# Products of 24 and 3 rows padded to 128 rows with zeros in a six-stage kernel

## The diff under test

`sel`, `wT` and the bias operand `cbr` get 128 rows. For the weights, the tile that is turned is widened from 24 to 128 columns, of which VectorE sets the last 104 to zero; the copy out of PSUM then writes 128 rows. `sel` is loaded with 104 zero rows. The bias is loaded on all partitions, split there, and each of its three parts is multiplied by a column of the identity so that it stays in one row; the sum of the three is written as fp32r. The three transfers and their semaphore go. The products that add the second biases of the first experts still read 24 rows of `wT`.

```diff
-        ones3 = sb("ones3", [PARTS, P], BF16)
+        onesr = sb("onesr", [P, P], F32R)
-        sel = sb("sel", [PARTS * E, E, P], F32R)
+        sel = sb("sel", [P, E, P], F32R)
...
-                self.wp = sb(name + "_wp", [P, cl, PARTS, E], BF16, where=where)
-                self.wT = sb(name + "_wT", [PARTS * E, cl * P], F32R, where=where)
+                self.rows = sb(name + "_rows", [P, cl, P], BF16, where=where)
+                self.wp = self.rows[:, :, 0:PARTS * E].rearrange("p c (j e) -> p c j e", e=E)
+                self.wT = sb(name + "_wT", [P, cl * P], F32R, where=where)
...
-        cb = sb_top("cb", [1, CD])
-        cbp = sb_top("cbp", [1, PARTS, CD], BF16)
-        cbr = sb_top("cbr", [PARTS, CD], BF16)
+        cb = sb_top("cb", [P, CD])
+        cbp = sb_top("cbp", [P, 2, CD], BF16)
+        cbr = sb_top("cbr", [P, CD], F32R)
...
-            sp.wait_ge(cb_ready, 1)
-            for j in range(PARTS):
-                sp.dma_start(cbr[j:j + 1, :], cbp[:, j, :]).then_inc(d_cb, 16)
...
-                    mm = pe.transpose(ps[0:PARTS * E, 6 + t, :].bitcast(BF16)[:, c % 4 * P:(c % 4 + 1) * P],
-                                      m.wp[:, c, :, :].rearrange("p j e -> p (j e)"), identb[:])
+                    mm = pe.transpose(ps[:, 6 + t, :].bitcast(BF16)[:, c % 4 * P:(c % 4 + 1) * P], m.rows[:, c, :], identb[:])
...
-                        pe.matmul(ps[:, 4 + t, :], m.b2q[:, j, :], m.wT[:, t * TT:(t + 1) * TT], start=(j == 0), stop=False)
+                        pe.matmul(ps[:, 4 + t, :], m.b2q[:, j, :], m.wT[0:PARTS * E, t * TT:(t + 1) * TT], start=(j == 0), stop=False)
...
-                        pe.wait_ge(d_cb, 16 * PARTS)
+                        pe.wait_ge(cb_ready, 1)
...
-                    pe.matmul(dst, ones3[:], cbr[:, 0:width], start=True, stop=False)
+                    pe.matmul(dst, onesr[:], cbr[:, 0:width], start=True, stop=False)
...
+                    if moe:
+                        dve.memset(moe.rows[:, :, PARTS * E:], 0.0)
...
-                act.activation(m.wT[:, t * TT:(t + 1) * TT], ps[0:PARTS * E, 6 + t, :].bitcast(BF16)[:, 0:TT], ACT.Copy)\
+                act.activation(m.wT[:, t * TT:(t + 1) * TT], ps[:, 6 + t, :].bitcast(BF16)[:, 0:TT], ACT.Copy)\
...
                 pool.tensor_copy(sel[:], self_[:])
+                pool.tensor_copy(onesr[:], ones[:])
...
-                pool.tensor_tensor(cbp[:, 2, :], cb[:], cbp[:, 1, :], ALU.subtract).then_inc(cb_ready, 1)
+                link(pool.tensor_tensor(cb[:], cb[:], cbp[:, 1, :], ALU.subtract))
+
+                link(pool.tensor_scalar(cb[:], cb[:], ident[:, 2:3], None, ALU.mult))
+                for j in range(2):
+                    link(pool.tensor_scalar(cbp[:, j, :], cbp[:, j, :], ident[:, j:j + 1], None, ALU.mult))
+                link(pool.tensor_tensor(cb[:], cb[:], cbp[:, 0, :], ALU.add))
+                pool.tensor_tensor(cbr[:], cb[:], cbp[:, 1, :], ALU.add).then_inc(cb_ready, 1)
```

More of the change, by code:

```diff
@@ L151, in build @@
         bng = sb("bng", [P, 2], where=sX)
-        self_ = sb("self", [PARTS * E, E, P], where=sX)
+        self_ = sb("self", [P, E, P], where=sX)
         sA = ExitStack()
@@ L415, in build @@
             "wl_out", "b2_ready"))
-        xr_ready, xrh_done, xrl_done, lead_ready, wk_ready, wkh_ready, wkl_ready, cb_ready, d_cb = (sem(n) for n in (
-            "xr_ready", "xrh_done", "xrl_done", "lead_ready", "wk_ready", "wkh_ready", "wkl_ready", "cb_ready", "d_cb"))
+        xr_ready, xrh_done, xrl_done, lead_ready, wk_ready, wkh_ready, wkl_ready, cb_ready = (sem(n) for n in (
+            "xr_ready", "xrh_done", "xrl_done", "lead_ready", "wk_ready", "wkh_ready", "wkl_ready", "cb_ready"))
         dt_mm, nm_ready, u_ready, a_ready, cum_mm, dec_ready, wst_ready = (sem(n) for n in (
@@ L2227, in _ @@
             pool.memset(ones[:], 1.0)
-            pool.memset(ones3[:], 1.0)
             pool.memset(rmsbias[:], RMS_EPS * 1e-5)
@@ L2286 @@
         "moe2_bg": np.broadcast_to(f("L3_ffn_bg"), (P, E)),
-        "sel": np.tile(np.repeat(np.eye(E, dtype=np.float32)[:, :, None], P, 2), (PARTS, 1, 1)),
+        "sel": np.concatenate([np.tile(np.repeat(np.eye(E, dtype=np.float32)[:, :, None], P, 2), (PARTS, 1, 1)),
+                               np.zeros((P - PARTS * E, E, P), np.float32)]),
         "tie": np.tile(np.tril(np.full((E, E), -np.finfo(np.float32).tiny, np.float32), -1), (P, 1, 1)),
@@ L2293 @@
         "cwb": np.broadcast_to(f("L3_attn_conv_w").T, (P, TAPS, CD)),
-        "cb": f("L3_attn_conv_b")[None, :],
+        "cb": np.broadcast_to(f("L3_attn_conv_b"), (P, CD)),
         "dtb": np.broadcast_to(f("L3_attn_dt_bias"), (P, NH)),
```

## What the kernel has to compute

```python
def moe(tokens, ...):                      # first: H = 128; second: H = 512
    ...                                    # top 2 of 8 experts, weights w_dense [token, E]
    for e in range(8):
        h = gelu(tokens @ W1[e] + b1[e])
        out = out + w_dense[:, e:e + 1] * (h @ W2[e] + b2[e])

def mamba(x, ...):
    ...
    conv = sum(xpad[:, k:k + L, :] * conv_w[:, k] for k in range(4)) + conv_b
    xBC = silu(conv)
    ...
```

## Baseline

| | before |
|---|---|
| time, median of 2 runs | 625.67 us |
| the profiled execution: its time / span of its slowest core | 614.1 us / 612.1 us |
| TensorE busy, share of the span | 557.1 us, 91% |
| VectorE, ScalarE, GpSimd busy | 394.0, 383.5, 198.5 us |
| mean granted TensorE clock, core 1 | 0.962 |
| share of TensorE in the chain of waits | 74% |

### One profiled run, no edit

One profiled execution on the slowest core, in us unless ns is written; L12 is line 12 of the kernel. 1 busy time (PEld: TensorE's weight loads), 2 busy tenths in 40 slices (PEclk: granted clock), 3 DMA queues, 4 the chain that ended last, 5 costly groups with the idle time before them and its releaser, 6 DMA issues.

```text
span 612.1 us, 11583 instructions; the slowest of 8 cores (607.0 to 612.1 us)
## 1 busy us (share of the span) xinstructions
PE 557.1 (91%) x4351; PEld 419.0 (68%) x4351; DVE 394.0 (64%) x745; ACT 383.5 (63%) x825; POOL 198.5 (32%) x250
## 2 busy tenths in 40 slices
PE   3689999999877988999999999999998998897997
PEld 2578888888733544677788888886654775365775
DVE  2687898989724454666777777663648684235565
ACT  4377877877733664677676656564744674237895
POOL 4344464656411331032233222235300157100222
PEclk9999999999979899999999999999969999698999
DMA  8500000000000000000000000201800000000000
GB/s 214 156 2 3 2 3 3 1 2 3 2 5 13 1 1 1 1 2 2 1 1 2 1 1 0 72 1 44 286 29 0 2 0 2 0 1 1 1 2 17
DMA packets 7392, 13.43 MB, mean 22 GB/s; under 512 B 4025, under 2 KB 5650, under 8 KB 6954
## 3 DMA queue, kind: packets, MB, share of 16 engines
q1 hardware_dynamic: 7338, 12.70, 7.0%
HBM read 12.17 MB, written 0.26 MB: 20 GB/s over the span
## 4 chain that ended last, share of the span: by engine, by line
PE 74%; DVE 10%; ACT 7%; issue 4%; POOL 2%; DMA 1%; PEld 1%; PEldq 1%; DVEq 0%; ACTq 0%; POOLq 0%
PE ps L304 11%; PE ps L305 10%; PE ps L306 10%; PE ps L857 5%; PE ps L653 5%; PE ps L619 5%; PE ps L640 4%; PE ps L630 2%; PE ps L588 2%; PE ps L700 1%; POOL prob L2120 1%; PE ps L739 1%; PE ps L1053 1%; PE ps L595 1%; PE ps L731 1%
## 5 line engine op out<-in xcount | busy, mean ns | idle before, releaser
L2146 POOL TENSOR_SCALAR prob<-prob,rsum 128x128 f32<-128x128 f32 (+3 forms) x64 | 47.8, 748 | 135.2 <-DVE rsum L1435 135.2
L300 DVE TENSOR_TENSOR pTl<-ps,pTh 128x512 fp32r<-128x512 f32 (+2 forms) x96 | 50.3, 552 | 48.0 <-ACT pTh L1916 47.9
L1739 ACT ACTIVATE od<-ps 32x256 f32<-32x256 f32 x128 | 48.0, 375 | 33.4 <-PE ps L653 32.3
L1916 ACT ACTIVATE pTh<-ps 128x512 fp32r<-128x512 f32 (+2 forms) x96 | 43.6, 489 | 26.4 <-PE ps L857 25.1
L2092 POOL TENSOR_TENSOR prob<-prob,sum 128x512 f32<-128x512 f32 x32 | 34.4, 1076 | 69.8 <-DVE sum L1269 69.8
L1907 ACT ACTIVATE prob<-ps,nmax 128x128 f32<-128x128 f32 (+3 forms) x64 | 47.6, 744 | 8.3 <-DVE nmax L1428 8.0
L300 DVE TENSOR_TENSOR moe_hl<-moe_h,moe_hh 128x512 fp32r<-128x512 f32 x48 | 35.1, 732 | 21.3 <-ACT moe_hh L1979 20.6
L1428 DVE TENSOR_REDUCE nmax<-ps 128x1 f32<-128x128 f32 (+3 forms) x64 | 47.9, 748 | 0.2 <-PE ps L847 0.2
L857 PE MATMUL ps<-ident,prob 128*128 128x128 f32 x288 | 43.2, 277 | 0.9 <-POOL prob L2146 0.8
L653 PE MATMUL ps<-probT,vw 64*128 64x128 f32 x512 | 38.0, 288 | 4.0 <-ACT vw L1730 3.9
L857 PEld LDWEIGHTS ps<-ident,prob 128*128 128x128 f32 x288 | 33.2, 141 | 10.2 <-POOL prob L2146 6.5
(11 more groups left out here) (330 smaller groups left out, 1458.8 us busy)
## 6 DMA issues: line engine op xcount, KB each, us to landing
moe_w<-in_moe_w SPq DMA_DIRECT2D x2, 2048.0 KB, 11.2
X<-in_x SPq DMA_DIRECT2D x4, 512.0 KB, 8.6
wqkvT<-in_wqkv SPq DMA_DIRECT2D x1, 1536.0 KB, 10.0
moe_w<-in_moe_w SPq DMA_DIRECT2D x2, 512.0 KB
wmaskf<-in_wmask SPq DMA_DIRECT2D x1, 768.0 KB, 6.6
cwb<-in_cwb SPq DMA_DIRECT2D x1, 640.0 KB
wproj<-in_wproj SPq DMA_DIRECT2D x1, 512.0 KB, 10.3
phi_low<-pg SPq DMA_DIRECT2D x4, 64.0 KB, 1.9
```

Of the source, the lines that this page charges most:

```text
L300: return eng.tensor_tensor(dst, whole, high.bitcast(F32), ALU.subtract)
L1739: ins = act.activation(od[r, n % 2, :, :, :].rearrange("p h s q -> p s h q"), own, ACT.Copy)
L2146: pool.tensor_scalar(pr, pr, rsum2[:, s % 4:s % 4 + 1], 1.0, ALU.mult, ALU.mult).then_inc(nm_done, 1)
```

## Timing with the edit

New time over old: 0.984, so faster.

| | before | after |
|---|---|---|
| time, median of all executions | 625.67 us | 607.35 us |
| ratio after to before, 95% interval | | 0.984 [0.981, 0.987] |
| profiled execution: its time / span of its slowest core | 614.1 / 612.1 us | 607.3 / 605.5 us |
| TensorE busy | 557.1 us | 543.8 us |
| granted clock, median of the cores of each die | 0.963, 0.965 | 0.969, 0.966 |

The change is faster by 1.6%, 8.2 to 11.9 us of 625.67; by the ratio the time is 0.984 x 625.67 = 615.7 us. The two medians lie further apart than that because the ratio leaves out executions in which one die ran at a lower clock than the other, of which the 625.67 contains some.

A forecast was written before the change was run, and what follows sets the result against it. TensorE was taken to set the end in both expert stages wherever 24-row products stand, the cost being row-count changes. Savings of 3.0 + 4.4 + 0.7 = 8.1 us gave 617.5 us, range 613.5 to 621.5.

The forecast's parts named there:

- largest term: First expert stage: padding the spreads was to save 4.4 us in all.
- The price of a pair: Spread and its full-height follower, at full clock: 0.86 - 0.46 = 0.40 us to give back; 0.58 at half clock.
- Second expert stage: 8 spreads x 0.40 = 3.2 us, taken as 3.0 because ScalarE, at 8.99 of 10, comes close.
- Mamba stage: Bias product and follower save 0.3 us a pair, only the last two or three on the path: 0.7 us.
- First expert stage: Of 16 spreads three stand against 24-row bias products; 13 pairs are left, 11 count, 4.4 us kept in all.
- 11 pairs, 3 at half clock and 8 at full: First expert stage: pairs that count, 1.7 us from the 3 and 3.2 from the 8, 4.4 kept.
- the last two fall where VectorE limits: First expert stage: the last two of 13 pairs gain nothing, as VectorE is 5.40 of 6 us busy there.
- The half clock: First expert stage: 10 us half-clock stretch, with 3 of the counted pairs in it, giving 1.7 us.
- a danger: Longer pauses before expert products bring half clock in second expert and mamba stages, 5 us each; with GpSimd work about 628 us.
- Added work hides: Memset runs during TensorE's broadcast of reciprocals, GpSimd's bias operations while it is idle, larger loads arrive long before use.
- The sum: Whole kernel: 3.0 + 4.4 + 0.7 = 8.1 us saved, giving 617.5 us.
- 13 pairs: First expert stage: pairs left of 16 spreads, since three stand against bias products that stay at 24 rows.

The follow-up runs named there:

- the six kernels of the experiments: Padded kernel with 24-row spreads in second (609.54 us) or first stage (610.92), 72-row (609.2) or 64-row spreads (613.54), bias put back (606.4, 606.7), 3-row fp32r bias product (607.7).

## Review

### Why the prediction was right in its sum and wrong in its largest term

**The main cause.** The kernel became 1.6% faster (607.35 us, ratio 0.984 [0.981, 0.987]; 0.984 x 625.67 = 615.7 us, against 617.5 forecast) because the 24-row products that spread the router's weights (the spreads) no longer stand between 128-row ones. The gain has two parts: the passages between row counts themselves, and a stretch at half clock that came with the 24-row spreads and went with them. At each passage the products on TensorE follow each other later: at full clock a 24-row product and the 128-row product behind it took 0.86 us in the chain of waits and take 0.46 once both have 128 rows. With only the 8 spreads of the second expert stage put back to 24 rows the pair was at 0.85 again and the kernel at 609.5 us; with only the 16 of the first put back, at 610.9. The cost is a step, not a slope: with spreads of 72 rows the second expert stage took 38.5 us from first to last spread, as with 128; with 64 rows 41.2, as with 24.

**The price of a pair: right.** The prediction read from the profile that a pair of spread and follower would give back 0.40 us. The chain after the change shows 0.40.

**Second expert stage: right.** Forecast 3.0 us, measured 3.1 (2.7 between first and last spread, 0.4 behind the last). ScalarE, 8.99 of 10 us busy before, went to 9.46 and TensorE stayed at 10 of 10: it was still the limit, just.

**Mamba stage: right.** Forecast 0.7 us from the 3-row bias products, measured 0.7 (62.6 to 61.9 us in the median of the cores), and 62.6 again with the bias products and their preparation put back as before.

**First expert stage: the total near, the step wrong.** The prediction counted 11 pairs, 3 at half clock and 8 at full, took 4.4 us of them as kept, and held that VectorE limits only the last two. Measured: 4.0 us. But at equal clock the switches are worth about 1.2 us there, not 4.4: with spreads of 64 rows three cores kept the full clock and took 27.5 to 27.6 us from first to last spread where 128 rows take 26.0, and 24-row spreads are another 0.4 us cheaper than 64-row ones (28.5 against 28.9 us on cores with the same 3.4 us at half clock). The failed step is "the last two fall where VectorE limits". Once the spreads are cheap, TensorE waits from about 450 us on, not from 464: for 2.5 us at 450, and for 2.0 at 454 and at 462. The chain of waits of the kernel after shows who for (core 4; the 1.18 us is the subtraction that GpSimd slows, on which more below):

```profile
450.12 0.52 issue
450.64 0.63 ACT moe_hh L1954
451.27 0.02 issue
451.29 1.18 DVE moe_hl L301
452.46 0.04 issue
452.51 0.50 PE ps L305
```

The high part of the expert's hidden values comes from ScalarE, the low part from VectorE behind it, and only then may TensorE go on. The prediction took VectorE's busy share (5.40 of 6 us) in one late window for the only limit and lower shares earlier for room. But the chain of TensorE, ScalarE and VectorE limits well before any of them is full: VectorE is busy for 7.37 of the 10 us from 450 to 460, and TensorE for 9.36.

**The half clock: missed.** The other 2.8 us of that stage came from a stretch at 1.2 GHz, 3.4 to 10.3 us long, that every core had before the change behind the pause for the router, and no core has after it. The prediction took this stretch as given, with three of its pairs in it, and saw a change of it only as a danger. With the first stage's spreads alone put back to 24 rows it returned on all eight cores. Over all profiles it came on 16 cores of 16 with spreads of 24 rows in this stage, 5 of 8 with 64, 6 of 8 with 72 and 0 of 32 with 128. Two errors of opposite sign met in the term of 4.4 us.

**"Added work hides": only in part.** The zeroing by VectorE left no trace in any stretch. GpSimd's 6 us of added operations on the bias did, though GpSimd itself was idle: VectorE's subtraction beside them took 811 in place of 692 ns in the mean, and one 1.18 us; with the bias prepared and added as before the first expert stage is 0.5 us shorter, and the end behind the start of the last sum 0.3 us shorter, for a reason that the profiles do not show. Against the 0.7 us of the mamba stage padding the bias thus brought nothing.

**The sum: near for the padded stages, short for the time.** 3.1 + 4.0 + 0.7 = 7.8 us in the medians of the cores, against 8.1 forecast; that they agree is partly luck, as the term of 4.4 shows. The time fell by 10 us (8.2 to 11.9), so the 8.1 lies just below the interval. Of the 7.8 the longer end takes 0.3. In the profiles the slowest core moved 1.3 us nearer to the median, as the half clock had struck cores unequally (28.5 to 31.5 us for the first expert stage before, 25.9 to 26.0 after, and 42.7 and 42.8 us in the second expert stage on the two slowest cores before, where the others had 41.2); this makes 8.8, and the rest is within the interval. The first three stages took 1.7 us longer in the profile after (246.4 us against 244.7 to the norm behind them). Most of this is not the change: the six kernels of the experiments, with nearly the same code there, reached that norm at 244.9 to 246.1 us. But all of them lie above the one profile of before, so a small cost of the larger loads is not excluded.

What stays open: why the clock holds with 128 rows and falls in part with 72, which cost the same time on TensorE. The runs show the order (none, some, all), not the reason.

### What to carry to other kernels

A product of 64, 24 or 3 rows among products of 128 cost two passages, here 0.2 us each. Pad it with zeros to 128 rows (72 were enough for the passage, but brought the half clock back on six cores of eight), or put small products next to each other, since three 24-row products in a row took 0.23 us each. Read the price from the follower, not from the small product's own duration, and add it up only where TensorE ends the waits: in the stage fed by a chain of three engines about 1.2 of 5.2 us (13 pairs at 0.40) arrived. Look also at the granted clock of the stretch: there it gave 2.8 us, more than the passages. And when padding needs work, look at what that work runs beside: here 0.5 of 0.7 us went back to a slowed subtraction on another engine.

### What the runs showed of the hardware

- The step lies between 64 and 72 rows: 41.2 and 38.5 us for the same stage, 0.85 and 0.46 us for the pair. There is a second one between 24 and 64: three 24-row products took 0.70 us behind a product of 24 rows, 0.89 behind one of 64 and 0.90 behind one of 128.
- The granted clock behind a pause went with the rows of the products, though the added ones hold zeros: with 24-row spreads it fell to half on all 16 cores, with 128-row spreads on none of 32. With spreads of 72 rows the six cores that fell lost 0.7 to 2.2 us of the first expert stage, though their products overlapped as with 128.
- What a product loses at a passage is as long as its own weight load. Against their times among 128-row products, the 3-row bf16 product lost 0.10 us (its load takes 91 ns), the same as fp32r 0.20 (181 ns), and the 128-row product behind either 0.21 (188 ns); among 128-row products such loads don't show.
- VectorE's subtraction of two 128x512 tensors took 0.69 us alone or beside GpSimd's multiplications by a column, and 0.80 and 1.17 us beside GpSimd's sums and differences of two 128x320 tensors.
